# Softplus on three engines: the positive part moves to ScalarE, the subtraction to GpSimd

## The chip, the core and the metric

The kernel runs on one core of a Trainium2 chip. The core has five engines that run beside each other and wait for each other through semaphores: TensorE (PE in the profile; its weight loads are PEld), VectorE (DVE), ScalarE (ACT), GpSimd (POOL) and SyncE (SP), which here only issues DMAs. The metric is the device time of one execution in microseconds, the median of several runs.

## The reference, cut to what matters

A graph convolution over 8192 nodes is followed by a Mamba block (a state-space scan) over the same 8192 rows, both with a residual:

```python
x = x + matmul(adj, matmul(layernorm(x), weight)) + bias
h = layernorm(x) @ W_fc1.T + b_fc1
xz = h @ W_in.T                      # u and z, 1024 channels each
u = silu(conv4(u)); dbc = u @ W_xproj.T
dt, B, C = split(dbc)                # 32, 16, 16
delta = softplus(dt @ W_dt.T + b_dt) # 1024 channels
h = exp(delta * A) * h + (delta * u) * B     # for every row in turn
y = (sum(h * C) + u * D) * silu(z)
x = x + (y @ W_out.T) @ W_fc2.T + b_fc2
```

The change concerns `softplus` alone. Before and after, it is computed as max(x, 0) + log(1 + e) - c, where e = exp(-|x|), and c = ((1 + e) - 1) - e is the rounding error of the sum 1 + e (to first order what the logarithm has to be corrected by).

## The kernel before, in words

The rows are cut into 32 chunks of 256 (`T`). A chunk has 64 slots: 8 groups of 128 channels (`d`) times 8 pairs of states (`np_`). In each slot VectorE does one scan (L860, 128x512, two states) and the product of the slot before with C (L869). All other work is laid beside these slots by hand: constants such as `AT_SP` and `AT_FIX` name the slot in which each engine does a piece, so the order on every engine is fixed. Chunk n runs its scans while the pieces of chunk n+1 (layer norm, projections, convolution, the first softplus) and the graph product of chunk n+2 run beside them. A loop body holds two chunks, `h` = 0 and 1; here a chunk is called even or odd by its number, and the loop body starts anew before every even one.

Per chunk, GpSimd makes 32 `bx` (delta*u*B for two slots, L459), adds the carried state to their heads (L466), and halves 20 pairs of products (L474). ScalarE makes the decays (`exps`, two exponentials a slot into PSUM, L605), reads PSUM results into SBUF, and copies the spread rows B and C (`read_bc`, L738) from PSUM. TensorE does the graph product (`gnn`, L1074: 128 products a chunk, each two recorded matmuls), the projections, the sums over states (L1094) and the spread of B and C (L1238).

The graph product of a chunk is laid into slots 10 to 63 and 0 to 4 by `gnn_schedule`: it gives each slot so many of the 128 products that TensorE's work per slot keeps pace with VectorE's, whose cost per slot `vector_work` estimates. In slot 8 VectorE adds bias and residual to the finished product (`read_gnn`, L849, tile `x1n`); TensorE's next step is the mean over it (slot 9, L1143).

Softplus is done for two channel groups at a time (g = 0 to 3, 128x512). ScalarE's part (`softplus`, L693) stands in slots `AT_SP` = 51, 3, 15, 24: |x|, exp(-|x|) into `spa`, 1 + e into `spw`, log(1 + e) into `spl`. VectorE's part stands in slots `AT_FIX` = 54, 6, 18, 38: `correct` (L911) makes c in `spw`, and a scan later, in the slot after, `rectify` (L917) makes max(x, 0) - c in `delta`. GpSimd's part (`softplus`, L489) stands in slots `AT_ADD` = 56, 8, 20, 40: it adds `spl` to `delta`, multiplies by u (`du`, L498), and three slots later scales the carried state (L507). ScalarE takes the decay of the carried state from the finished delta one slot after `AT_ADD` (`cut_off`, L713). The part g = 0 belongs to the chunk that comes next. The semaphores are `sp_act` (ScalarE's steps), `sp_dve` (VectorE's two steps) and `sp_pool` (GpSimd's).

Of the kernel before, what the change touches and what calls it, by code (L numbers as in the profile page):

```python
# [9 lines left out]
ALU = mybir.AluOpType  # L10
ACT = mybir.ActivationFunctionType
# [11 lines left out]
E = DI // P  # L23
# [74 lines left out]
AT_FIX = (54, 6, 18, 38)  # L98
# [13 lines left out]
def count(s, h, per, n):  # L112

    return s * (2 * per) + (h * per + n)
# [32 lines left out]
def vector_work(i):  # L147

    w = 4.0
    w += 2.2 * (i in AT_SKIP) + 1.5 * (i - 1 in AT_SKIP) + 1.5 * (i == AT_STORE) + 2.2 * (i == AT_GREAD)  # L150
    w += 1.5 * (i in (AT_MEAN + 1, AT_XN))
    w += 2.6 * (i in AT_FIX) + 1.9 * (i - 1 in AT_FIX)
    return w


# [17 lines left out]
def graph_mamba_program(nc, adj_g, x_tok, x_fm, gnn_w, w_fc1, w_in_t, w_out, w_fc2_t, w_xp_t, w_dt_t,  # L173
# [11 lines left out]
    with ExitStack() as ctx:  # L185
        def sb(name, shape, dt=F32):
            return ctx.enter_context(nc.sbuf_tensor(name, shape, dt))
# [4 lines left out]
        def sem(name):  # L192
            return ctx.enter_context(nc.semaphore(name))
# [11 lines left out]
        delta = sb("delta", [P, E, T])  # L205
# [6 lines left out]
        spa = sb("spa", [P, 2 * T])  # L212
        sq = spa[:, :].rearrange("p (f t) -> p f t", f=FH)
        spw = sb("spw", [P, 2 * T])
        spl = sb("spl", [P, 2 * T])
# [83 lines left out]
        x_read = sem("x_read")  # L299
        sp_act = sem("sp_act")  # L300
        sp_dve = sem("sp_dve")
        sp_pool = sem("sp_pool")
        exp_done = sem("exp_done")
        bx_raw = sem("bx_raw")
# [122 lines left out]
        def _(pool):  # L427
# [61 lines left out]
            def softplus(s, h, g, i):  # L489

                dl = delta[:, 2 * g:2 * g + 2, :].rearrange("p a t -> p (a t)")
                if i == AT_ADD[g]:
                    pool.wait_ge(sp_dve, count(s, h, E, 2 * g + 2))
                    pool.wait_ge(sp_act, count(s, h, 2 * E, 4 * g + 4))
                    pool.tensor_tensor(dl, dl, spl[:, :], ALU.add).then_inc(sp_pool, 1)  # L495
                if i == AT_ADD[g] + 1:
                    pool.wait_ge(sp_pool, count(s, h, E, 2 * g + 1))
                    pool.tensor_tensor(du[:, 2 * g:2 * g + 2, :].rearrange("p a t -> p (a t)"), dl,  # L498
                                       u[:, h, 2 * g:2 * g + 2, :].rearrange("p a t -> p (a t)"),
                                       ALU.mult).then_inc(sp_pool, 1)  # L500
                if i == AT_ADD[g] + 3:
                    pool.wait_ge(h0_decay, count(s, h, E, 2 * g + 2))
                    if not (isinstance(s, int) and s == 0 and h == 0):
                        pool.wait_ge(st_done, count(s, h, SLOTS, (2 * g + 2) * PAIRS - SLOTS))
                    else:
                        pool.wait_ge(st_zero, 2)
                    pool.tensor_tensor(h0[:, 2 * g:2 * g + 2, :], h0[:, 2 * g:2 * g + 2, :], state[:, 2 * g:2 * g + 2, :],  # L507
                                       ALU.mult).then_inc(h0_done, 1)
# [33 lines left out]
        def _(act):  # L542
# [66 lines left out]
            def pieces(s, h, i):  # L609

                if i == AT_HOLD:
# [4 lines left out]
                    for f in range(FH):  # L616
                        ins = act.activation(hold[:, h, f, :], x1n[:, f, :], ACT.Identity,
                                             bias=cols[:, C_B2 + f:C_B2 + f + 1])
                    ins.then_inc(held, 1)
                if i == AT_MEAN + 2:  # L620
                    act.wait_ge(ln_xc, count(s, h, 1, 1))
                    if not (isinstance(s, int) and s == 0 and h == 0):

                        act.wait_ge(sp_dve, count(s, h, E, -5))
                    act.activation(sq[:, :, :], xc[:, :, :], ACT.Square).then_inc(ln_sq, 1)
                if i == AT_RSTD:
                    act.wait_ge(p_mm, count(s, h, GROUPS, G_VAR + 1))
# [4 lines left out]
                for g in range(E // 2):  # L632
                    if i == AT_UREAD[g]:
# [5 lines left out]
                        for a in range(2):  # L639
                            e = 2 * g + a  # L640
                            act.activation(uraw[:, e, HIST:HIST + T], m_bank[in_bank(G_U[g])][:, a * T:(a + 1) * T], ACT.Identity,  # L641
                                           bias=bcin[:, e:e + 1]).then_inc(u_raw, 1)
                    if i == AT_CREAD[g]:
                        act.wait_ge(p_mm, count(s, h, GROUPS, G_C[g] + 1))
                        for a in range(2):
                            e = 2 * g + a
                            act.activation(u[:, h, e, :], m_bank[in_bank(G_C[g])][:, a * T:(a + 1) * T], ACT.Identity,  # L647
                                           bias=cols[:, C_CONVB + e:C_CONVB + e + 1]).then_inc(u_conv, 1)
                    if i == AT_ZREAD[g]:
                        act.wait_ge(p_mm, count(s, h, GROUPS, G_Z[g] + 1))  # L650
                        for a in range(2):
                            e = 2 * g + a
                            act.activation(z[:, h, e, :], m_bank[in_bank(G_Z[g])][:, a * T:(a + 1) * T], ACT.Identity,
                                           bias=bcin[:, E + e:E + e + 1]).then_inc(z_raw, 1)
# [38 lines left out]
            def softplus(s, h, g, i):  # L693

                if i == AT_SP[g]:


                    c = count(s, h, 2 * E, 4 * g)
                    act.wait_ge(x_read, count(s, h, E, 2 * g + 2))
                    again = not (isinstance(s, int) and s == 0 and h == 0 and g == 0)  # L700
                    if again:
                        act.wait_ge(sp_dve, count(s, h, E, 2 * g))
                    x2 = delta[:, 2 * g:2 * g + 2, :].rearrange("p a t -> p (a t)")
                    act.activation(spa[:, :], x2, ACT.Abs).then_inc(sp_act, 1)
                    act.wait_ge(sp_act, c + 1)
                    act.activation(spa[:, :], spa[:, :], ACT.Exp, scale=-1.0).then_inc(sp_act, 1)
                    act.wait_ge(sp_act, c + 2)
                    act.activation(spw[:, :], spa[:, :], ACT.Identity, bias=1.0).then_inc(sp_act, 1)  # L708
                    if again:
                        act.wait_ge(sp_pool, count(s, h, E, 2 * g - 1))  # L710
                    act.activation(spl[:, :], spa[:, :], ACT.Ln, bias=1.0).then_inc(sp_act, 1)

            def cut_off(s, h, g, i):  # L713
# [69 lines left out]
        def _(dve):  # L783
# [95 lines left out]
            def gate(s, h, k, following):  # L879

                dve.wait_ge(y_skip, count(s, h, E, 2 * k + 2))
                dve.wait_ge(silu_done, count(s, h, 2, 2))
                if k == 0:
                    dve.wait_ge(u_hist, count(s, h, 1, 1 + following))
                    if not (isinstance(s, int) and s == 0 and h == 0):
                        dve.wait_ge(o_mm, count(s, h, 1, 0))
                y = m_bank[Y_BANK[k]][:, :].rearrange("p (a t) -> p a t", a=2)
                dve.tensor_tensor(y2[:, 2 * k:2 * k + 2, :], y, z[:, h, 2 * k:2 * k + 2, :], ALU.mult).then_inc(y_done, 1)  # L888
# [9 lines left out]
            def pieces(s, h, i):  # L898

                if i == AT_MEAN + 1:  # L900
                    dve.wait_ge(p_mm, count(s, h, GROUPS, G_MEAN + 1))
                    if not (isinstance(s, int) and s == 0 and h == 0):
                        dve.wait_ge(split, count(s, h, SPLITS, 0))
                    m = m_bank[in_bank(G_MEAN)][:, 0:T].unsqueeze(1).to_broadcast([P, FH, T])
                    dve.tensor_tensor(xc[:, :, :], x1n[:, :, :], m, ALU.subtract).then_inc(ln_xc, 1)
                if i == AT_XN:
                    dve.wait_ge(ln_rstd, count(s, h, 1, 1))
                    r = m_bank[in_bank(G_VAR)][:, T:2 * T].unsqueeze(1).to_broadcast([P, FH, T])
                    dve.tensor_tensor(xc[:, :, :], xc[:, :, :], r, ALU.mult).then_inc(ln_xn, 1)
# [4 lines left out]
                dve.scalar_tensor_tensor(spw[:, :], spw[:, :], -1.0, spa[:, :], ALU.add,  # L914
                                         ALU.subtract).then_inc(sp_dve, 1)

            def rectify(s, h, g):  # L917

                dve.wait_ge(sp_dve, count(s, h, E, 2 * g + 1))
                x2 = delta[:, 2 * g:2 * g + 2, :].rearrange("p a t -> p (a t)")  # L920
                dve.scalar_tensor_tensor(x2, x2, 0.0, spw[:, :], ALU.max, ALU.subtract).then_inc(sp_dve, 1)  # L921

            def first_step(s, h, i, before, following):


                for g in range(E // 2):
                    if i == AT_FIX[g]:
                        if g > 0:
                            correct(s, h, g)
                        elif following:  # L930
                            correct(s + h, 1 - h, g)
                for k in range(E // 2):
                    if i == AT_SKIP[k]:
                        if k < 2:
                            add_skip(s, h, k)
                        elif before:
                            add_skip(s - 1 + h, 1 - h, k)

            def second_step(s, h, i, before, following):

                for g in range(E // 2):
                    if i == AT_FIX[g]:
                        if g > 0:
                            rectify(s, h, g)
                        elif following:
                            rectify(s + h, 1 - h, g)
                for k in range(E // 2):
                    if i == AT_SKIP[k]:
                        if k < 2:
                            gate(s, h, k, following)  # L950
                        elif before:
                            gate(s - 1 + h, 1 - h, k, True)
# [25 lines left out]
            for i in range(SLOTS):  # L978
                pieces(0, 0, i)
                if i == AT_FIX[0]:  # L980
                    correct(0, 0, 0)
                    rectify(0, 0, 0)
            iteration(0, before=False)
            with dve.Fori(1, n_sup - 1) as s:
                iteration(s)
# [360 lines left out]
```

## Time and profile before

| | us |
|---|---|
| median of 3 runs | 4651.93 (4649.81 to 4658.04) |
| profiled execution | 4642.1 |
| its span | 4640.3 |

| engine | busy us | share of the span |
|---|---|---|
| TensorE | 4294.8 | 93% |
| VectorE | 4116.9 | 89% |
| GpSimd | 3830.2 | 83% |
| ScalarE | 3496.0 | 75% |

The span runs from the first to the last instruction of the profiled execution. The share of an engine is its busy time over the whole span; what a stage is limited by has to be read from that stage: which engine pauses there, and what its last wait was for. An instruction's idle time "before it" is that of its engine, and the arrow names what ended it. The mean granted clock of TensorE is 0.958 of its full speed.

### The profile page before, as it was taken

To read this page: it belongs to the slowest core of one execution; us is meant where nothing else is said; L and a number is where in the kernel's file an instruction comes from. 1 tells how busy PE (TensorE), PEld (TensorE's weight loads), DVE (VectorE), ACT (ScalarE), POOL (GpSimd) and SP (SyncE) were. 2 spreads that over 40 slices of the span, in tenths; PEclk is the share of its full clock that TensorE was granted. 3 is DMA by queue.
4 is the path that set the end of the run, shared out by engine and by line. 5 is a ranking of instruction groups with operands and counts; after the bars stand their busy time and mean duration, and the time that the engine had idled before them with its cause. 6 is when DMAs were issued, how large, how long until landed. Compare 5 with 4: busy or idle time off the path is not lost.

```text
span 4640.3 us, 86685 instructions
## 1 busy us (share of the span) xinstructions
PE 4294.8 (93%) x22400; PEld 3649.0 (79%) x22400; DVE 4116.9 (89%) x5136; ACT 3496.0 (75%) x9388; POOL 3830.2 (83%) x3211
## 2 busy tenths in 40 slices
PE   7989999999999999999999999999999999999974
PEld 6878888787888878788787878878787887878753
DVE  6029999898999989899998989999998998999999
ACT  2048878787887878788787878878787887878885
POOL 1039889888988989898898989988898988989997
PEclk9899999999999999999999999999999999999976
DMA  6444333344443334343333434333343433344300
GB/s 238 151 149 141 127 123 123 111 151 132 138 131 113 127 115 151 129 141 128 111 128 119 151 125 145 124 115 123 124 151 122 144 123 118 121 128 150 103 1 5
DMA packets 311109, 585.93 MB, mean 126 GB/s; under 512 B 34736, under 2 KB 34992, under 8 KB 309968
## 3 DMA queue, kind: packets, MB, share of 16 engines
q1 hardware_dynamic: 310480, 578.99, 38.2%
q8 instruction: 218, 3.57, 0.3%
q14 instruction: 411, 3.37, 0.2%
HBM read 562.08 MB, written 16.78 MB: 125 GB/s over the span
## 4 chain that ended last, share of the span: by engine, by line
PE 57%; DVE 14%; POOL 11%; issue 11%; ACT 5%; DVEq 1%; DMA 1%; ACTq 0%; POOLq 0%; SPq 0%
PE g L1074 21%; PE m L1175 9%; PE y L1094 8%; PE m L1202 8%; POOL bx L459 8%; DVE hx L860 8%; PE m L1127 3%; ACT bc L738 3%; DVE pr L869 2%; PE m L1224 2%; POOL pr L474 1%; ACT hx L605 1%; PE m L1143 1%; PE m L1119 1%; PE m L1238 1%
## 5 line engine op out<-in xcount | busy, mean ns | idle before, releaser
L860 DVE TENSOR_TENSOR_SCAN hx<-hx,bx 128x512 f32<-128x512 f32 x2048 | 2492.5, 1217 | 104.4 <-ACT hx L605 57.7
L459 POOL TENSOR_TENSOR bx<-du,bc 128x1024 f32<-128x1024 f32 x1024 | 2450.2, 2393 | 61.7 <-ACT bc L738 29.4
L1074 PE MATMUL g<-adj_sb,sup_sb 128*128 128x256 f32 x8192 | 1942.3, 382 | 2.2 <-DVE x1n L849 1.1
L605 ACT ACTIVATE hx<-delta,a_neg 128x256 f32<-128x256 f32 x4096 | 1789.8, 469 | 66.1
L1074 PEld LDWEIGHTS g<-adj_sb,sup_sb 128*128 128x128 f32 x8192 | 1510.0, 191 | 207.0 <-issue 20.6
L869 DVE TENSOR_TENSOR pr<-hx,bc 128x512 f32<-128x512 f32 x2048 | 1376.8, 672 | 112.8 <-PE y L1094 112.8
L1094 PE MATMUL y<-ident,pr 128*128 128x128 f32 x5632 | 785.8, 283 | 148.6 <-issue 73.4
L1094 PEld LDWEIGHTS y<-ident,pr 128*128 128x128 f32 x5632 | 688.6, 146 | 254.1 <-issue 109.7
L474 POOL TENSOR_TENSOR pr<-pr 128x512 f32<-128x512 f32 x640 | 813.3, 1271 | 1.3 <-DVE pr L869 1.0
L601 ACT ACTIVATE state<-hx 128x2 f32<-128x2 f32 x2044 | 338.1, 165 | 560.8 <-DVE pr L869 536.1
L1202 PE MATMUL m<-xc,wc 128*128 128x256 f32 x2048 | 486.0, 380 | 1.1 <-ACT uraw L641 1.1
L1175 PE MATMUL m<-uraw,taps 128*128 128x256 f32 x2048 | 463.3, 378 | 0.0
L1175 PEld LDWEIGHTS m<-uraw,taps 128*128 128x128 f32 x2048 | 385.0, 189 | 53.2
L1202 PEld LDWEIGHTS m<-xc,wc 128*128 128x128 f32 x2048 | 380.3, 191 | 48.5 <-ACT uraw L641 1.8
L738 ACT ACTIVATE bc<-m 128x512 f32<-128x512 f32 x512 | 283.5, 585 | 139.3 <-PE m L1238 138.4
L466 POOL TENSOR_TENSOR bx<-bx,h 128x4 f32<-128x4 f32 x1024 | 228.7, 223 | 155.4 <-POOL bx L459 14.8
L1127 PE MATMUL m<-uraw,wo 128*128 128x256 f32 x1024 | 275.2, 418 | 1.0 <-DVE uraw L888 1.0
L495 POOL TENSOR_TENSOR delta<-delta,spl 128x512 f32<-128x512 f32 x128 | 162.8, 1272 | 118.8 <-DVE delta L921 116.6
L1127 PEld LDWEIGHTS m<-uraw,wo 128*128 128x128 f32 x1024 | 210.6, 213 | 33.7 <-DVE uraw L888 1.2
L1238 PE MATMUL m<-xs,pick 96*128 96x256 bf16 x1024 | 194.5, 283 | 36.4 <-ACT bc L738 23.4
L445 POOL TENSOR_TENSOR uraw<-uraw,one 128x24 f32<-128x24 f32 x32 | 7.4, 230 | 253.6 <-ACT u L647 253.6
L914 DVE SCALAR_TENSOR_TENSOR spw<-spw,spa 128x512 f32<-128x512 f32 x128 | 147.4, 1152 | 62.8 <-ACT spw L708 62.8
(96 smaller groups left out, 3144.4 us busy)
## 6 DMA issues: line engine op xcount, KB each, us to landing
adj_sb<-adj_g SPq DMA_DIRECT2D x1024, 256.0 KB, 2.9
sup_sb<-support SPq DMA_DIRECT2D x1024, 256.0 KB, 3.4
delta<-x_tok SPq DMA_DIRECT2D x16, 512.0 KB, 3.7
support<-ysb SPq DMA_DIRECT2D x16, 512.0 KB, 2.9
xin<-x_fm SPq DMA_DIRECT2D x32, 256.0 KB, 2.6
out<-ob SPq DMA_DIRECT2D x32, 256.0 KB, 2.0
bc<-w_in_t SPq DMA_DIRECT2D x2, 2048.0 KB, 11.8
bx<-w_out SPq DMA_DIRECT2D x2, 1024.0 KB, 9.8
```

The costliest lines, as they stand in the source:

```text
L459: pool.tensor_tensor(bx[:, k:k + 2, :].rearrange("p s (a t) -> p (s a) t", a=2), v, bc[:, 0, np_:np_ + 2, :].rearrange("p s (a t) -> p (s ...
L474: pool.tensor_tensor(lo, lo, hi, ALU.add).then_inc(pr_halved, 2)
L601: act.activation(state[:, dl, 2 * nl:2 * nl + 2], last, ACT.Copy).then_inc(st_done, 1)
L605: ins = act.activation(hx_bank[i % HX_RING][:, a * T:(a + 1) * T], delta[:, d, :], ACT.Exp, scale=a_neg[:, n:n + 1])
L738: act.activation(bc[:, w, np_, :], m_bank[in_bank(G_BC + n)][:, :], ACT.Copy).then_inc(bc_done, 1)
L860: dve.tensor_tensor_scan(hx, hx, bx[:, i % BX_RING, :], 0.0, ALU.mult, ALU.add).then_inc(scan_done, 1)
L869: dve.tensor_tensor(pr[:, i % PR_RING, :], hx_bank[i % HX_RING][:, :], bc[:, 1, np_, :], ALU.mult).then_inc(pr_done, 1)
L1074: ins = pe.matmul(g_bank[:, f * T:(f + 1) * T], sup_sb[:, r % RING, kt % KL * F + f * P:kt % KL * F + (f + 1) * P], adj_sb[:, r % RING, kt ...
L1094: ins = pe.matmul(y_bank[:, b * P:(b + 1) * P], pr[:, i % PR_RING, a * T + b * P:a * T + (b + 1) * P], ident[:, :], is_transpose=True, sta ...
L1127: ins = pe.matmul(m_bank[O_BANK][:, f * T:(f + 1) * T], wo[:, d, f * P:(f + 1) * P], y2[:, d, :], start=(n == 0), stop=(d == E - 1), skip_ ...
L1175: ins = pe.matmul(m_bank[in_bank(G_C[g])][:, a * T:(a + 1) * T], taps[:, e * TAPS + j, :], uraw[:, e, j:j + T], start=(j == 0), stop=(j == ...
L1202: ins = pe.matmul(m_bank[in_bank(n)][:, a * T:(a + 1) * T], wc[:, f, e * P:(e + 1) * P], xc[:, f, :], start=(f == 0), stop=(f == FH - 1))
```

## The change

ScalarE makes the positive part in place with one more function (Relu), between exp(-|x|) and 1 + e. VectorE keeps `correct` and loses `rectify`. GpSimd adds the logarithm as soon as ScalarE is done, then waits for `correct` and for its own addition, and subtracts c. The new semaphore `sp_sum` counts the additions; `sp_dve` now counts one step for each g. ScalarE's wait for GpSimd's part of the g before stands ahead of 1 + e (which overwrites `spw`) and no longer only ahead of the logarithm. `vector_work` loses the weight 1.9 of the slot after each correction, so `gnn_schedule` gives another distribution of the products.

```diff
-    w += 2.6 * (i in AT_FIX) + 1.9 * (i - 1 in AT_FIX)
+    w += 2.6 * (i in AT_FIX)
...
+        sp_sum = sem("sp_sum")
...
                 if i == AT_ADD[g]:
-                    pool.wait_ge(sp_dve, count(s, h, E, 2 * g + 2))
                     pool.wait_ge(sp_act, count(s, h, 2 * E, 4 * g + 4))
-                    pool.tensor_tensor(dl, dl, spl[:, :], ALU.add).then_inc(sp_pool, 1)
+                    pool.tensor_tensor(dl, dl, spl[:, :], ALU.add).then_inc(sp_sum, 1)
+                    pool.wait_ge(sp_dve, count(s, h, E // 2, g + 1))
+                    pool.wait_ge(sp_sum, count(s, h, E // 2, g + 1))
+                    pool.tensor_tensor(dl, dl, spw[:, :], ALU.subtract).then_inc(sp_pool, 1)
...
                     if again:
-                        act.wait_ge(sp_dve, count(s, h, E, 2 * g))
+                        act.wait_ge(sp_dve, count(s, h, E // 2, g))
                     x2 = delta[:, 2 * g:2 * g + 2, :].rearrange("p a t -> p (a t)")
                     act.activation(spa[:, :], x2, ACT.Abs).then_inc(sp_act, 1)
                     act.wait_ge(sp_act, c + 1)
                     act.activation(spa[:, :], spa[:, :], ACT.Exp, scale=-1.0).then_inc(sp_act, 1)
+                    act.activation(x2, x2, ACT.Relu)
                     act.wait_ge(sp_act, c + 2)
-                    act.activation(spw[:, :], spa[:, :], ACT.Identity, bias=1.0).then_inc(sp_act, 1)
                     if again:
                         act.wait_ge(sp_pool, count(s, h, E, 2 * g - 1))
+                    act.activation(spw[:, :], spa[:, :], ACT.Identity, bias=1.0).then_inc(sp_act, 1)
                     act.activation(spl[:, :], spa[:, :], ACT.Ln, bias=1.0).then_inc(sp_act, 1)
...
-            def rectify(s, h, g):
-
-                dve.wait_ge(sp_dve, count(s, h, E, 2 * g + 1))
-                x2 = delta[:, 2 * g:2 * g + 2, :].rearrange("p a t -> p (a t)")
-                dve.scalar_tensor_tensor(x2, x2, 0.0, spw[:, :], ALU.max, ALU.subtract).then_inc(sp_dve, 1)
-
...
-                for g in range(E // 2):
-                    if i == AT_FIX[g]:
-                        if g > 0:
-                            rectify(s, h, g)
-                        elif following:
-                            rectify(s + h, 1 - h, g)
```

## Rows read from the trace of the kernel before

**Rows 1.** Stages (us; PE, PEld, DVE, ACT, POOL; clock): odd chunk 13, last chunk.

```profile
2068.00:2204.00 136.00, 131.67 (x701) 112.01 (x700) 125.65 (x153) 111.26 (x301) 121.44 (x101) 0.97 0.41 134
...
4501.00:4626.00 125.00, 60.92 (x266) 48.36 (x266) 124.27 (x148) 81.62 (x232) 112.64 (x92) 0.61 0.01 3
```

**Rows 2.** Waits of TensorE, 576 to 4238 us: us, times, longest.

```profile
PE m L1143 <- DVE x1n L849: 92.9, 27, 4.1
PE y L1094 <- issue: 73.4, 13, 6.1
PE m L1238 <- ACT bc L738: 15.4, 27, 0.9
```

**Rows 3.** Groups by line, whole span: count, busy us, mean ns, idle us before.

```profile
L1074 PE MATMUL g<-adj_sb,sup_sb 128*128 128x256 f32 x8192 | 1942.3, 382 | 2.2 <-DVE x1n L849 1.1 <-DMA sup_sb<-support 1.0
...
L495 POOL TENSOR_TENSOR delta<-delta,spl 128x512 f32<-128x512 f32 x128 | 162.8, 1272 | 118.8 <-DVE delta L921 116.6
...
L921 DVE SCALAR_TENSOR_TENSOR delta<-delta,spw 128x512 f32<-128x512 f32 x128 | 114.6, 895 | 0.0
...
L711 ACT ACTIVATE spl<-spa 128x512 f32<-128x512 f32 x128 | 78.5, 613 | 0.0
...
L659 ACT ACT_TABLE_LOAD x32 | 41.1, 1283 | 0.6
```

**Rows 4.** Timeline of VectorE, odd chunk, slots 6 and 7: start us, us.

```profile
2083.25 0.68 DVE L914 SCALAR_TENSOR_TENSOR spw<-spw,spa 128x512 f32<-128x512 f32 x1
...
2085.77 0.93 DVE L921 SCALAR_TENSOR_TENSOR delta<-delta,spw 128x512 f32<-128x512 f32 x1
2086.62 0.68 DVE L888 TENSOR_TENSOR uraw<-m,z 128x512 f32<-128x512 f32 x1
```

**Rows 5.** Timeline of TensorE, odd chunk, the mean in slot 9.

```profile
2090.45 2.08 PE L1143 MATMUL m<-x1n,ones 128*128 128x256 f32 x4 [3.41 <-DVE x1n L849]
```

**Rows 6.** Timeline of VectorE, even chunk, slots 6 and 7.

```profile
2223.99 0.68 DVE L914 SCALAR_TENSOR_TENSOR spw<-spw,spa 128x512 f32<-128x512 f32 x1
...
2226.50 0.67 DVE L921 SCALAR_TENSOR_TENSOR delta<-delta,spw 128x512 f32<-128x512 f32 x1
```

**Rows 7.** Timeline of GpSimd, even chunk, slots 5 to 8.

```profile
2221.26 2.37 POOL L459 TENSOR_TENSOR bx<-du,bc 128x1024 f32<-128x1024 f32 x1 [2.16 <-DVE hx L860]
2223.77 0.20 POOL L466 TENSOR_TENSOR bx<-bx,h 128x4 f32<-128x4 f32 x1
2227.26 1.27 POOL L495 TENSOR_TENSOR delta<-delta,spl 128x512 f32<-128x512 f32 x1 [3.28 <-DVE delta L921]
```

**Rows 8.** Timeline of GpSimd and VectorE, even chunk, slot 38.

```profile
2288.84 1.27 POOL L474 TENSOR_TENSOR pr<-pr 128x512 f32<-128x512 f32 x1
...
2288.92 1.74 DVE L914 SCALAR_TENSOR_TENSOR spw<-spw,spa 128x512 f32<-128x512 f32 x1
```

**Rows 9.** Timeline of GpSimd, ScalarE, TensorE, odd chunk, slots 55 to 60.

```profile
2185.55 2.87 POOL L459 TENSOR_TENSOR bx<-du,bc 128x1024 f32<-128x1024 f32 x1
...
2191.40 1.27 POOL L495 TENSOR_TENSOR delta<-delta,spl 128x512 f32<-128x512 f32 x1
2192.75 1.28 POOL L498 TENSOR_TENSOR du<-delta,u 128x512 f32<-128x512 f32 x1
...
2192.71 0.51 ACT L718 ACTIVATE h<-a_neg,delta 128x16 f32<-128x16 f32 x2 [0.78 <-POOL delta L495]
...
2195.37 0.39 PE L1238 MATMUL m<-xs,pick 96*128 96x256 bf16 x2 [0.47 <-ACT bc L738]
```

**Rows 10.** Groups by line, VectorE, the last chunk.

```profile
L921 DVE SCALAR_TENSOR_TENSOR delta<-delta,spw 128x512 f32<-128x512 f32 x3 | 4.9, 1632 | 0.0
```

**Rows 11.** Stages after the mean, odd and even chunk, clock third from last.

```profile
2090.00:2095.00 5.00, 4.54 (x11) 3.65 (x12) 5.00 (x8) 3.31 (x11) 4.26 (x5) 0.50 0.14 52
2231.00:2236.00 5.00, 5.00 (x29) 4.51 (x30) 5.00 (x7) 2.85 (x10) 4.20 (x4) 1.00 0.19 57
```

**Rows 12.** Timeline of GpSimd, odd chunk, slot 6.

```profile
2083.34 2.81 POOL L459 TENSOR_TENSOR bx<-du,bc 128x1024 f32<-128x1024 f32 x1
```

More of the change, by code:

```diff
@@ L622, in pieces @@
                     if not (isinstance(s, int) and s == 0 and h == 0):
-                        act.wait_ge(sp_dve, count(s, h, E, -5))
+                        act.wait_ge(sp_dve, count(s, h, E // 2, -2))
                     act.activation(sq[:, :, :], xc[:, :, :], ACT.Square).then_inc(ln_sq, 1)
@@ L981, in _ @@
                     correct(0, 0, 0)
-                    rectify(0, 0, 0)
             iteration(0, before=False)
```

## Prediction

> **What bounds the kernel now.** The busy shares come first on the page: the four engines differ too little, and a share over the whole span doesn't say who waits for whom. So I read one chunk as a stage [rows 1]: in 136.00 us TensorE is busy 131.67, VectorE 125.65, GpSimd 121.44, ScalarE 111.26. Then the waits of TensorE alone, over the 27 chunks from 576 to 4238 us [rows 2]. There the reader sees what decides: in 3662 us TensorE waits 92.9 us, once a chunk (27 times), for `x1n`, which VectorE makes out of the finished graph product; 73.4 us for its own instructions where the loop body of two chunks starts again ("issue"); and 15.4 us for ScalarE's copies `bc`. The rest is nothing beside these. From the mean at slot 9 to slot 59 TensorE runs without a pause, in a written order, so what VectorE, GpSimd or ScalarE gain there is only a longer wait for TensorE. Two stretches are open to this change: slots 4 to 8, where VectorE alone sets when `x1n` comes, and slots 56 to 62, where the first softplus of the next chunk is finished and the `bc` copies start.
>
> **The change part by part.** *Removed from VectorE:* 128 `rectify`, 114.6 us busy in all, mean 895 ns [rows 3]. Four a chunk, in slots 7, 19, 39 and 55. Three of them lie beside a TensorE that never stops. The one in slot 7 is on the path. In an odd chunk it starts at 2085.77 and the next instruction at 2086.62 [rows 4], so 0.85 us go, and TensorE's wait for `x1n`, 3.41 us there [rows 5], gets shorter by as much. In an even chunk it takes 0.67 us [rows 6]; with the same overlap of 0.08 at its end, 0.59 go.
>
> *GpSimd's addition no longer waits for VectorE.* GpSimd sat idle 116.6 us ahead of it, all told [rows 3], but that idle time is off TensorE's path, so I enter nothing for it. What it brings is a new meeting. In the even chunk GpSimd has caught up: its `bx` starts at 2221.26, released by VectorE's scan, then the small addition on the heads at 2223.77, 0.20 long, and then it waits 3.28 us for the rectify [rows 7]. Now the addition follows at once, at 2223.97 at the latest, and VectorE's `correct` starts at 2223.99 [rows 6]. The two don't run beside each other: at 2288.84 a GpSimd operation of 1.27 us had begun 0.08 us before a `correct`, and that one took 1.74 us instead of 0.68 [rows 8, 6]. With a few hundredths between them, `correct` of slot 6 would end about 1.14 us later (the 1.06 of that row, and a little more because the addition starts closer to it), and with the 0.59 gone `x1n` of an even chunk comes 0.55 us later than before. Bounds: 0.59 gained, if VectorE begins first; 0.55 lost. I take the loss: 0.02 to 0.07 us ahead is near the 0.08 of the row.
> The Trainium skill ("SBUF — State Buffer", section "Who interferes with whom") has this as a rule: a VectorE instruction with two SBUF inputs and a GpSimd one that reads SBUF exclude each other for the whole instruction, and the one that issues first wins. The trace agrees (1.74 us against 0.68 [rows 8, 6]). By that rule the change takes away a wait that kept the two apart.
>
> *Added to GpSimd:* one subtraction of 128x512 in each softplus. Its twin, the addition, takes 1272 ns [rows 3], and a successor that needs its result started 1.35 us after it (2191.40 to 2192.75 [rows 9]). Four a chunk make 5.4 us. In slots 8, 20 and 40 that is hidden: the waiting for rectify is there to fill, and TensorE needs nothing of it soon. In slot 56 it is not: ScalarE's decay waits for the finished delta (0.78 us at 2192.71), the `bc` copies stand behind it in ScalarE's order, and TensorE's spread behind those (0.47 us at 2195.37) [rows 9]. Late by: 1.35 for the subtraction, 0.5 for the Relu, which ScalarE does ahead of the split that GpSimd waits for (613 ns for its like [rows 3], some of it in a gap), less 0.5, since no rectify holds up the `bx` at 2185.55 any more (2.87 us against 2.37 [rows 9, 7]). That is 1.35. Early by: the rectify of slot 39, whose loss moves VectorE, and ScalarE behind it, ahead by 0.82 us in the mean (895 ns less the overlap [rows 3]); and the plan of the graph product. With the weight 1.9 gone from the slots after a correction, that plan puts two products fewer into slot 19 and spreads them; worked out with the new weights, one product fewer has been done from slot 19 to 35, where VectorE waits for TensorE's sums. A product is two recorded matmuls, 0.47 us (1942.3 us for 8192 [rows 3]). Together 1.29. So the tail moves by +0.1 us a chunk; bounds -0.5 (TensorE's own order allows no more than the one product) and +1.35 (nothing comes early).
>
> *Added to ScalarE:* 128 Relu, 613 ns each at most, 78 us. Over the chunk ScalarE has 25 us to spare [rows 1]; the one in slot 51 is in the tail above, the one in slot 3 ends before `correct` of slot 6 asks for its inputs, the others lie beside TensorE.
> Relu needs its function in ScalarE's loaded tables. The Trainium skill ("ScalarE: Activation LUTs", section "Table sets: the hidden batching unit") says that cheap functions, relu among them, are in every set; by that no load is added. No run here shows a Relu.
>
> *The ends.* The last chunk has no graph product and VectorE is busy 124.27 of 125 us [rows 1]: here the rectifies are on the path. Its three took 4.9 us [rows 10], of which 1.8 is work (0.6 each) and the rest waiting for GpSimd, which may fall on another instruction; I take 3. The first softplus of all runs with nothing beside it: plus 1.35 and 0.5, less 0.6, 1.2 us. Ends: -1.8.
>
> **Sum.** 15 odd chunks at -0.85 = -12.8; 15 even chunks at +0.55 = +8.3; the tail 30 times +0.1 = +3; ends -1.8. Total -3.3 us. The profiled execution took 4642.1 us (span 4640.3 and 1.8 around it); it would take 4639. The median of the three runs, 4651.9, is 9.8 above the profiled one, so there I forecast 4648. A difference of 0.2%, 9.3 us, is about what a measurement here can tell from nothing. So: no measurable change.
>
> **The rivals.** *The path keeps its relief (faster).* If `correct` isn't held up in even chunks: 30 chunks at -0.72 in the mean, -22 us. And the wait for `x1n` falls from 3.41 to 2.6 us: after it TensorE's granted clock stood at 0.50 in the odd chunk, 11 matmuls in 5 us, and at 1.00 in the even one, 29 matmuls [rows 11]. Five microseconds at half speed cost 2.5; if the clock holds in ten of the 15 odd chunks, 25 us more. With ends and tail 4603 to 4630; 4610 as its time. For it: the even chunk kept its clock after its wait. Against: GpSimd is busy 121 us of 136 [rows 1], so a `correct` rarely meets an idle GpSimd.
> *A `correct` behind a `bx` (slower).* In the odd chunk `correct` starts at 2083.25, 0.09 us ahead of the next `bx` [rows 4, 12]. If GpSimd comes a tenth of a microsecond sooner against VectorE, that `bx` of 2.37 us goes first and `x1n` is 2.3 us later: 15 times 2.3 = 34 us. It decides from that 0.1 us on, so I give it half the odd chunks, 17 us; with the tail at +0.5 instead of +0.1 (12 us) that is 4648 + 29 = 4677, and 4676 as its time; with all chunks 4694. For it: in slot 6 of the odd chunk GpSimd runs with no wait at all. Against: both move with TensorE.
> *The wait only changes its name.* If the subtraction waits for `correct` as the addition did for rectify, GpSimd gains nothing, and nothing is lost: 4650.
> *Relu loads a table.* Two loads of 1283 ns [rows 3] for each of 128: 4652 + 328 = 4980. The rule above speaks against it.
>
> **How the numbers follow.** Forecast 48%, with an own range of 4634 to 4662; faster rival 25%; slower rival 20%; the wait renamed 4%; the table 3%. Of the forecast's 48, 30 lie within 0.2%, 15 below, 3 above. Faster: 15 + 25 = 40. Same: 30 + 4 = 34. Slower: 3 + 20 + 3 = 26. The range, 4606 to 4680, reaches past the own times of both rivals and leaves out their far ends and the table.
>
> **What would show it.** TensorE's wait before the mean: about 2.6 us in odd chunks and 3.7 in even ones if I am right; 2.6 in both for the faster rival; over 5 in odd ones for the slower. `correct` of slot 6 in even chunks: some 1.8 us instead of 0.68. ScalarE's wait for the finished delta in slot 57 and TensorE's for `bc`: within 0.3 us of before; a microsecond more would make the tail the bound. GpSimd's addition without its wait, the subtraction without one of its own, except in slot 20. A half clock in other chunks than before could move the sum by more than any term of it, and would make me wrong without one of the steps being so.

## The result, and the profile after

The changed kernel takes 4634.24 us (median of 5 runs, 4628.57 to 4638.44), the kernel before 4651.01 beside it (5 runs, 4649.72 to 4658.04): a ratio of 0.9959, 95% interval 0.9946 to 0.9971. It is faster by 0.4%, some 17 us, where the forecast was no measurable change. The two profiled executions lie nearer to each other, 4642.1 and 4634.34 us: that of before was 8.9 us under its median. So the traces can explain 7.8 of the 16.8 us.

The busy line of the page of the changed kernel:

```profile
PE 4277.5 (92%) x22400; PEld 3631.8 (78%) x22400; DVE 4027.3 (87%) x5008; ACT 3542.9 (76%) x9516; POOL 3961.4 (86%) x3339
```

VectorE has lost 89.6 us and GpSimd has gained 131.2, so the two now stand almost level. TensorE has lost 17.3 us with the same 22400 matmuls: a first sign of the clock.

Waits of TensorE in the same stretch as [rows 2]: us in total, times, longest.

```profile
PE m L1134 <- DVE x1n L853: 83.9, 27, 3.6
PE y L1085 <- issue: 68.9, 13, 5.8
PE m L1229 <- ACT bc L742: 31.2, 27, 1.2
```

The wait for `x1n` fell by 9.0 us, that for the `bc` copies doubled (+15.8), the one at the loop's start fell by 4.5. Waits alone have not made the kernel faster.

Groups by line, whole span: count, busy us, mean ns, idle us before and what ended it.

```profile
L498 POOL TENSOR_TENSOR delta<-delta,spw 128x512 f32<-128x512 f32 x128 | 162.7, 1271 | 24.7 <-DVE spw L918 8.2
L495 POOL TENSOR_TENSOR delta<-delta,spl 128x512 f32<-128x512 f32 x128 | 162.7, 1271 | 0.1
L710 ACT ACTIVATE delta<-delta 128x512 f32<-128x512 f32 x128 | 78.6, 614 | 0.0
L662 ACT ACT_TABLE_LOAD x32 | 41.1, 1283 | 0.6
```

The addition no longer waits at all (0.1 us against 116.6 [rows 3]). The subtraction costs what its twin costs, 1271 ns, Relu 614. The table loads number 32 to a line as before: Relu brings none.

The timeline of VectorE, GpSimd and TensorE around slot 6 and the mean, odd chunk 13 (start us, us), beside [rows 4, 5, 12]:

```profile
2079.90 0.75 DVE L918 SCALAR_TENSOR_TENSOR spw<-spw,spa 128x512 f32<-128x512 f32 x1
...
2078.82 1.27 POOL L475 TENSOR_TENSOR pr<-pr 128x512 f32<-128x512 f32 x1
2080.06 2.80 POOL L460 TENSOR_TENSOR bx<-du,bc 128x1024 f32<-128x1024 f32 x1
...
2086.30 1.13 PE L1134 MATMUL m<-x1n,ones 128*128 128x256 f32 x4 [2.61 <-DVE x1n L853]
```

The reader sees `correct` (L918) begin at 2079.90, while GpSimd's halving (L475) runs until 2080.09: it ends about 0.07 us later than alone. The `bx` begins 0.16 us after `correct` and so comes second, as in [rows 12]. TensorE's wait is 2.61 us instead of 3.41.

The same place in the even chunk after it, beside [rows 6, 7]:

```profile
2217.16 0.20 POOL L467 TENSOR_TENSOR bx<-bx,h 128x4 f32<-128x4 f32 x1
2217.30 1.27 POOL L495 TENSOR_TENSOR delta<-delta,spl 128x512 f32<-128x512 f32 x1
2219.20 1.27 POOL L498 TENSOR_TENSOR delta<-delta,spw 128x512 f32<-128x512 f32 x1 [0.63 <-DVE spw L918]
...
2217.37 1.75 DVE L918 SCALAR_TENSOR_TENSOR spw<-spw,spa 128x512 f32<-128x512 f32 x1
...
2224.78 1.80 PE L1134 MATMUL m<-x1n,ones 128*128 128x256 f32 x4 [3.61 <-DVE x1n L853]
```

Here the addition (L495) starts 0.07 us ahead of `correct`, which takes 1.75 us instead of 0.68. TensorE waits 3.61 us.

The tail of odd chunk 13, beside [rows 9]:

```profile
2175.03 0.61 ACT L710 ACTIVATE delta<-delta 128x512 f32<-128x512 f32 x1
2175.55 0.61 ACT L714 ACTIVATE spw<-spa 128x512 f32<-128x512 f32 x1
...
2176.20 0.83 DVE L918 SCALAR_TENSOR_TENSOR spw<-spw,spa 128x512 f32<-128x512 f32 x1 [0.19 <-ACT spw L714]
...
2181.49 2.36 POOL L460 TENSOR_TENSOR bx<-du,bc 128x1024 f32<-128x1024 f32 x1
2184.15 1.27 POOL L495 TENSOR_TENSOR delta<-delta,spl 128x512 f32<-128x512 f32 x1
2185.56 1.28 POOL L498 TENSOR_TENSOR delta<-delta,spw 128x512 f32<-128x512 f32 x1
2186.92 1.27 POOL L501 TENSOR_TENSOR du<-delta,u 128x512 f32<-128x512 f32 x1
...
2186.87 0.51 ACT L722 ACTIVATE h<-a_neg,delta 128x16 f32<-128x16 f32 x2 [1.50 <-POOL delta L498]
...
2189.49 0.39 PE L1229 MATMUL m<-xs,pick 96*128 96x256 bf16 x2 [1.16 <-ACT bc L742]
```

Relu (L710) has pushed 1 + e (L714) back, and `correct` (L918) now waits 0.19 us for it. From L495 to L501 the three GpSimd operations run on end: the subtraction stands where the product with u stood. ScalarE now waits 1.50 us for the finished delta (0.78 before), TensorE 1.16 us for `bc` (0.47 before).

Stages (us; busy of PE, PEld, DVE, ACT, POOL; granted clock third from last): five microseconds after the mean, then the whole odd chunk, beside [rows 11, 1]; then chunks 4 to 28 together.

```profile
2086.00:2091.00 5.00, 4.70 (x28) 4.25 (x29) 5.00 (x7) 3.23 (x11) 4.86 (x5) 1.00 0.14 52
2064.00:2197.00 133.00, 128.41 (x696) 109.57 (x694) 122.81 (x150) 111.79 (x302) 125.89 (x105) 1.00 0.41 136
840.75:4231.25 3390.50, 3200.15 (x16994) 2728.91 (x16993) 3094.27 (x3725) 2739.18 (x7373) 3083.81 (x2575) 0.98 0.40 129
```

Chunks 4 to 28 of the kernel before:

```profile
845.85:4238.57 3392.72, 3208.98 (x16982) 2739.55 (x16981) 3159.80 (x3825) 2699.65 (x7267) 2979.51 (x2474) 0.97 0.40 129
```

After the shorter wait the clock stays at 1.00 (28 matmuls in 5 us) where it stood at 0.50 (11). Added up over the 12 odd chunks from 5 to 27, the stretches at 0.50 that begin around the mean (6 us before it to 12 after) last 61 us before and 14 now; over the 13 even ones, whose wait has grown, 24 and 34. Over the 25 chunks TensorE is busy 8.8 us less; its waits there add up to 6.6 more (`x1n` -6.4, loop start -4.5, `bc` +14.5, the variance's input +3.0). That leaves -2.2 us for 25 chunks. The rest of the 7.8 us: the first scan comes 2.4 later, chunks 0 to 3 are 7.5 shorter (the waits before the mean 2.7 us instead of 4.0 in three of them, and the clock), the end 0.5. The profiled gain is thus TensorE's shorter busy time, which goes with the higher clock, and the first chunks'; what the shorter waits give, the longer tail takes.

### The profile page after: what moved, and what is told of

It is laid out like the page before. It is cut to its first block, busy times and chain, and to the rows that moved or that the text cites. A ratio compares the mean times of both kernels' runs of the same rounds, so it can differ in the third digit from the quotient of the medians.

```text
span 4632.5 us, 86842 instructions
## 1 busy us (share of the span) xinstructions
PE 4277.5 (92%) x22400; PEld 3631.8 (78%) x22400; DVE 4027.3 (87%) x5008; ACT 3542.9 (76%) x9516; POOL 3961.4 (86%) x3339
## 4 chain that ended last, share of the span: by engine, by line
POOL 39%; PE 25%; issue 20%; DVE 8%; ACT 6%; POOLq 1%; DMA 1%; DVEq 0%; ACTq 0%; SPq 0%
POOL bx L460 30%; PE g L1065 8%; DVE hx L864 4%; PE m L1166 4%; PE y L1085 3%; PE m L1193 3%; POOL pr L475 3%; ACT bc L742 3%; POOL delta L495 2%; PE m L1118 2%; ACT hx L608 2%; POOL bx L467 1%; POOL du L501 1%; DVE pr L873 1%; POOL delta L498 1%
## 5 line engine op out<-in xcount | busy, mean ns | idle before, releaser
L475 POOL TENSOR_TENSOR pr<-pr 128x512 f32<-128x512 f32 x640 | 813.9, 1272 | 3.0 <-issue 3.0
L1118 PE MATMUL m<-uraw,wo 128*128 128x256 f32 x1024 | 265.4, 406 | 0.8 <-DVE uraw L892 0.8
L918 DVE SCALAR_TENSOR_TENSOR spw<-spw,spa 128x512 f32<-128x512 f32 x128 | 148.2, 1158 | 68.9 <-ACT spw L714 68.9
L1229 PEld LDWEIGHTS m<-xs,pick 96*128 96x128 bf16 x1024 | 84.5, 101 | 143.0 <-ACT bc L742 121.2
```

The lines of the kernel that those rows point to most:

```text
L475: pool.tensor_tensor(lo, lo, hi, ALU.add).then_inc(pr_halved, 2)
L1118: ins = pe.matmul(m_bank[O_BANK][:, f * T:(f + 1) * T], wo[:, d, f * P:(f + 1) * P], y2[:, d, :], start=(n == 0), stop=(d == E - 1), skip_ ...
```

## The experiments

Theory A was: TensorE's wait before the mean, and the clock after it, make the gain; the tail takes part of it back. Rival B: the new plan of the graph product makes it. Each kernel was timed beside the kernel before; ratios are to that, with 95% intervals. Waits are TensorE's, before the mean unless said otherwise.

**The plan alone, and the softplus alone.** The kernel before with one weight changed:

```diff
-    w += 2.6 * (i in AT_FIX) + 1.9 * (i - 1 in AT_FIX)
+    w += 2.6 * (i in AT_FIX)
```

> The kernel before with the new weight alone: the softplus as it was, only the graph product is laid out anew. Theory A (the gain of 16.8 us comes from the rectify that is gone ahead of the graph product's reading in slot 7, and from the clock behind it): TensorE's wait before the mean stays at 3.1 us in even and 3.4 to 3.9 in odd chunks, and the time within 5 us of before, 4646 to 4656. Theory B (the new layout of the graph product brings the gain): 4634.

Measured 4663.44 us, ratio 1.0017 (1.0008 to 1.0026): slower, so B falls. But A had not expected the odd chunks' wait to grow either. Odd chunk 9 of this kernel, timeline:

```profile
1541.49 2.47 DVE L914 SCALAR_TENSOR_TENSOR spw<-spw,spa 128x512 f32<-128x512 f32 x1
...
1541.05 2.37 POOL L459 TENSOR_TENSOR bx<-du,bc 128x1024 f32<-128x1024 f32 x1
...
1550.21 2.07 PE L1143 MATMUL m<-x1n,ones 128*128 128x256 f32 x4 [4.93 <-DVE x1n L849]
```

The `bx` starts 0.44 us ahead of `correct`, which takes 2.47 us; the wait is 4.93. So it was in 8 of the 12 odd chunks from 5 to 27. This is the slower rival of the prediction, brought about by moving a few products.

The changed kernel with that weight put back (the same edit the other way round):

> The changed kernel with the old weight 1.9 put back, so that the graph product is laid out as before and only the softplus is moved. Theory A: 4634 within 5 us, waits before the mean of 2.6 us in odd and 3.6 in even chunks as in the changed kernel. Theory B: back at 4646 to 4656.

Measured 4643.08 us, 0.9973 (0.9964 to 0.9983), between the two theories. Even waits are 3.6 us as expected, odd ones 3.06: `correct` starts 0.62 us behind the start of the halving instead of 1.08 and takes 1.20. The plan alone costs, and with the change it may help (0.9959 against 0.9973, the intervals overlap): it sets by some tenths of a microsecond how the engines meet in slot 6. In the tail it costs. Odd chunk 13 of old_plan, timeline:

```profile
2187.76 1.27 POOL L495 TENSOR_TENSOR delta<-delta,spl 128x512 f32<-128x512 f32 x1
...
2193.10 0.39 PE L1229 MATMUL m<-xs,pick 96*128 96x256 bf16 x2 [0.73 <-ACT bc L742]
```

TensorE waits 0.73 us here and 1.16 with the new plan; over the stretch of [rows 2] the waits for `bc` add up to 22.2 us against 31.2.

**One group in the new way, and all but one.** The kernel before with the new order for g = 1 only, cut to its core, and its opposite, slot7_kept, with `OLD = (1,)` and the new weight:

```diff
+OLD = (0, 2, 3)
...
+                    if g in OLD:
+                        pool.wait_ge(sp_rec, nth(OLD, s, h, g))
+                        pool.wait_ge(sp_act, count(s, h, 2 * E, 4 * g + 4))
+                        pool.tensor_tensor(dl, dl, spl[:, :], ALU.add).then_inc(sp_pool, 1)
+                    else:
...
+                    if g not in OLD:
+                        act.activation(x2, x2, ACT.Relu)
...
+                for g in OLD:
+                    if i == AT_FIX[g]:
+                        if g > 0:
+                            rectify(s, h, g)
```

> The kernel before with only the second softplus of a chunk (g = 1, the one of slots 3 to 9) done in the new way, the other three and the weight as before. Theory A: the waits of 2.6 us in odd and 3.6 in even chunks, the clock of odd chunks at 0.99 to 1.00, and the tail of the chunk as before; as the tail costs the changed kernel some 0.5 us a chunk more than before, this one is faster than it: 4615 to 4630. Theory B: 4651.

Measured 4622.97 us, 0.9938 (0.9925 to 0.9950). Its waits, 576 to 4238 us:

```profile
PE m L1165 <- DVE x1n L871: 85.3, 27, 3.6
PE m L1260 <- ACT bc L760: 15.8, 27, 1.0
```

The wait for `x1n` is nearly that of the changed kernel, the wait for `bc` that of before: as A expected, the gain of the change without its tail.

> The changed kernel with the second softplus (g = 1) left in the old way and the other three in the new one. Theory A: the waits before the mean at 3.1 us in even and 3.4 to 3.9 in odd chunks, the clock of odd chunks at 0.975 again, the tail's loss of some 0.5 us a chunk left alone: 4655 to 4670. Theory B: 4634.

Measured 4643.31 us, 0.9975 (0.9966 to 0.9984): the waits were as A said (3.1 and 3.5 us; 28.9 us for `bc`), the time was not. The clock of the runs tells why in part. At a mean granted clock of 0.958 and 0.959 two of the eleven took 4654.83 and 4652.62 us, which is where before stands; four at 0.964 or 0.965 took 4637.91 to 4644.17, two at 0.966 4636.36 and 4639.48. Before had 0.957 to 0.961. So the faster runs are those with the higher clock. The trace is of the run at 4652.62 us: that the faster ones waited as long is likely, but not shown, and why the clock holds more often here stays open.

**Is it slot 7 of VectorE, or what GpSimd and ScalarE do?** slot7_alone with an instruction of the same kind in the place of rectify:

```diff
+                if i == AT_FIX[1]:
+                    x2 = u[:, h, 2:4, :].rearrange("p a t -> p (a t)")
+                    dve.scalar_tensor_tensor(scr[:, :], x2, 0.0, x2, ALU.max, ALU.subtract)
```

> slot7_alone with an instruction on VectorE in the place of the removed rectify: the same kind and size, on two inputs that nobody waits for, its result read by nobody. Theory A: TensorE's wait before the mean grows by the 0.6 to 0.85 us that it takes, to 3.3 to 3.9 us in odd and 4.2 in even chunks, the half clock after it comes back in odd chunks, and the time with it: 4648 to 4660. Rival F (the gain lies in GpSimd's or ScalarE's order, not in VectorE's slot 7): 4620 to 4630.

Measured 4676.41 us, 1.0066 (1.0052 to 1.0080). That is slower than A had said too (4648 to 4660). Rival F falls: one instruction on VectorE in slot 7 costs all of the gain and more. The waits are 3.8 us in odd and 4.9 in even chunks, the latter 0.7 over what I expected. The timeline of slots 6 and 7 of even chunk 8 shows why:

```profile
1411.39 1.76 DVE L937 SCALAR_TENSOR_TENSOR spw<-spw,spa 128x512 f32<-128x512 f32 x1
1414.99 1.37 DVE L966 SCALAR_TENSOR_TENSOR scr<-u 128x512 f32<-128x512 f32 x1
...
1414.54 1.27 POOL L484 TENSOR_TENSOR pr<-pr 128x512 f32<-128x512 f32 x1
```

`correct` (L937) meets the addition, and in slot 7 the filler (L966) meets a halving (L484): 1.37 us, where the rectify of even chunks had taken 0.67 [rows 6].

**The meeting in slot 6 taken out.** One wait ahead of the addition, in the changed kernel and then in slot7_alone:

```diff
                 if i == AT_ADD[g]:
+                    if g == 1:
+                        pool.wait_ge(sp_dve, count(s, h, E // 2, g + 1))
                     pool.wait_ge(sp_act, count(s, h, 2 * E, 4 * g + 4))
```

> The changed kernel with one wait more: for g = 1 GpSimd's addition waits for VectorE's correct, so the two can't meet in slot 6 of even chunks. Theory A: correct there 0.68 us instead of 1.8, TensorE's wait before the mean 2.5 us instead of 3.6 in even chunks, 15 times 1.1 us and some half clock less: 4610 to 4618. Rival E: 4634.

Measured 4613.95 us, 0.9932 (0.9920 to 0.9944): A. Its waits:

```profile
PE m L1136 <- DVE x1n L855: 72.5, 28, 2.8
PE m L1231 <- ACT bc L744: 31.1, 27, 1.2
```

`correct` takes 0.68 us in all even chunks, the wait there is 2.54 us. The change had let an addition start that nobody needed yet, and that cost 1.07 us in every even chunk.

> The kernel with the new way for g = 1 alone (slot7_alone), and in it GpSimd's addition put behind the wait for VectorE's correct, ahead of which it stood. Theory A (the wait ahead of the mean and the clock behind it make the time): in even chunks correct of slot 6 takes 0.68 us again, TensorE's wait before the mean there falls from 3.6 to 2.5 us, in odd chunks it stays at 2.6: 30 chunks at the short wait, 15 times 1.1 us less and less half clock: 4598 to 4612. Rival E (a short wait in even chunks is worth nothing, since what is gained there is waited for at the loop's start): 4620 to 4626 as slot7_alone.

Measured 4620.34 us, 0.9943 (0.9929 to 0.9956): no better than slot7_alone. Even chunks wait 2.5 us as expected, but in 9 of 12 odd ones `correct` took 2.57 to 2.62 us, since the `bx` was 0.3 us ahead; the wait is 4.5 us in those. What the even chunks won, the odd ones lost. Rival E's number came, not its reason.

**The tail in the old way.** The changed kernel, its new weight included, with the selection by `OLD` of slot7_alone set otherwise (shown against that one):

```diff
-OLD = (0, 2, 3)
+OLD = (0,)
```

> The changed kernel with the softplus of the next chunk (g = 0, slots 51 to 56) left in the old way, the other three in the new one. Theory A: TensorE's wait for the bc copies falls from 31 us (27 waits, 1.2 us each) back to 16, the waits before the mean stay at 2.6 and 3.6 us: 4615 to 4622. Rival G (the tail is not on the path, what is late there is caught up elsewhere): 4634.

Measured 4661.01 us, 1.0034 (1.0022 to 1.0046): far from A, worse than G. The wait for `bc` did fall, to 12.2 us. But in all 12 odd chunks:

```profile
1540.23 2.53 DVE L936 SCALAR_TENSOR_TENSOR spw<-spw,spa 128x512 f32<-128x512 f32 x1
...
1539.85 2.36 POOL L468 TENSOR_TENSOR bx<-du,bc 128x1024 f32<-128x1024 f32 x1
...
1548.41 1.20 PE L1165 MATMUL m<-x1n,ones 128*128 128x256 f32 x4 [4.39 <-DVE x1n L871]
```

The `bx` is 0.38 us ahead of `correct`, which ends 0.55 us after it; the wait is 4.39 us. It looks as if GpSimd, with 1.4 us less to do in the tail, came to slot 6 sooner. If that meeting is the whole reason for the loss, a wait that holds this `bx` back must turn the loss into a gain:

```diff
+                    if i == AT_ADD[1]:
+                        pool.wait_ge(sp_dve, count(s, h, E // 2, 2))
                     if i % 2 == 0:
                         if i + BX_AHEAD < SLOTS:
                             unit_pair(s, h, i + BX_AHEAD)
```

> tail_old, with GpSimd's bx of its slot 8 (and what is behind it) put behind a wait for VectorE's correct of slot 6. Theory A (tail_old was slow since that bx of 2.4 us starts 0.4 us ahead of correct in odd chunks and holds it to 2.5 us): correct takes at most 0.8 us in odd and 0.7 in even chunks, TensorE's waits before the mean are 2.6 and 2.5 us instead of 4.4 and 3.6, and with the wait for the bc copies at 12 us, as there, the ratio to before is 0.987 to 0.992. Rival G (the tail isn't on the path, and the old way for g = 0 costs the time by itself): still slower than before, ratio 1.000 or more.

Measured 4583.6 us (5 runs, 4580.87 to 4585.74), 0.9846 (0.9833 to 0.9859): 1.5% faster than before and the fastest kernel of the study. Its waits, and odd chunk 9 in its timeline:

```profile
PE m L1167 <- DVE x1n L873: 71.2, 28, 2.5
PE m L1262 <- ACT bc L762: 12.7, 27, 0.5
```

```profile
1524.51 0.68 DVE L938 SCALAR_TENSOR_TENSOR spw<-spw,spa 128x512 f32<-128x512 f32 x1
...
1525.35 2.37 POOL L468 TENSOR_TENSOR bx<-du,bc 128x1024 f32<-128x1024 f32 x1 [0.83 <-DVE spw L938]
...
1530.85 1.13 PE L1167 MATMUL m<-x1n,ones 128*128 128x256 f32 x4 [2.54 <-DVE x1n L873]
```

GpSimd stands still 0.83 us for `correct`, and that is cheap: the wait before the mean is 2.54 us in odd and even chunks alike. The gain went beyond the range I gave.

The same wait in slot7_alone:

> slot7_order with that wait of GpSimd ahead of its bx of slot 8 in place of the one ahead of the addition. Theory A (slot7_order brought nothing since in odd chunks the bx starts 0.3 us ahead of correct): waits before the mean of 2.6 us in odd chunks instead of 4.5 and 2.5 in even ones, ratio to before 0.987 to 0.992. Rival H (GpSimd, held back, is late with later bx): 0.994 as slot7_order, and VectorE waits for bx.

Measured 4599.2 us, 0.9876 (0.9861 to 0.9891): A. `correct` takes 0.68 us in 10 of 12 odd chunks (halvings, which the wait doesn't hold back, meet it in the other two). Beside tail_old_guard it lacks the new way for g = 2 and 3 and the new plan.

**Can the subtraction stay on GpSimd in the tail?** after_order with g = 0 two slots earlier in GpSimd's order:

```diff
-AT_ADD = (56, 8, 20, 40)
+AT_ADD = (54, 8, 20, 40)
```

> after_order with GpSimd's addition and subtraction of g = 0 two slots earlier in its order (AT_ADD 54 for 56; the product with u and the decay move along). Theory A (the tail is on the path, and its lateness is the subtraction in GpSimd's order, not ScalarE's Relu): TensorE's wait for the bc copies falls from 1.15 to about 0.5 us a chunk, 30 times 0.65 is 20 us less than after_order: ratio to before 0.987 to 0.990. Rival H (GpSimd has no room: the bx of the next slots come late, VectorE waits for them instead): 0.993 or more.

Measured 4617.97 us, 0.9923 (0.9910 to 0.9937): no gain over after_order. Odd chunk 9, timeline:

```profile
1637.06 0.51 ACT L724 ACTIVATE h<-a_neg,delta 128x16 f32<-128x16 f32 x2 [2.14 <-POOL delta L500]
...
1642.26 0.39 PE L1231 MATMUL m<-xs,pick 96*128 96x256 bf16 x2 [1.09 <-ACT bc L744]
```

The delta is done 2.65 us earlier against TensorE's order, but ScalarE's decay moved along, and ScalarE now stands still 2.14 us in an earlier place, ahead of the exponentials; TensorE still waits 1.09 us for `bc`. The experiment had moved two things. The next one moves the decay back (and takes the wait of tail_old_guard in place of after_order's):

```diff
+AT_CUT = (57, 9, 21, 41)
...
-                if i == AT_ADD[g] + 1:
+                if i == AT_CUT[g]:
                     act.wait_ge(sp_pool, count(s, h, E, 2 * g + 1))
```

> early54 with ScalarE's decay back in its slot 57 (in early54 it had moved along to 55, and ScalarE stood still ahead of the exponentials of the next slots), the scaling of the carried state with it, and with the wait ahead of the bx of slot 8 as in tail_old_guard. All four softplus are in the new way. Theory A (the tail was late by the subtraction's place in GpSimd's order and nothing else): delta is done 2.6 us earlier, nobody waits for it in slot 57, TensorE waits 0.5 us for the bc copies, and the ratio to before is that of tail_old_guard, 0.983 to 0.987. Rival H (GpSimd has no room for the subtraction ahead of slot 62): the bx of slots 58 to 62 come late, VectorE waits for them, TensorE's wait for the copies stays at 1 us or more: 0.990 or more.

Measured 4618.69 us, 0.9924 (0.9910 to 0.9937): rival H, though `bc` is in time. Waits of TensorE (first two lines) and VectorE:

```profile
PE y L1088 <- POOL pr L476: 17.7, 28, 0.9
PE m L1232 <- ACT bc L745: 12.7, 27, 0.5
...
DVE hx L867 <- POOL bx L468: 52.7, 27, 2.0
```

And the tail of odd chunk 9 in its timeline:

```profile
1639.40 1.27 POOL L499 TENSOR_TENSOR delta<-delta,spw 128x512 f32<-128x512 f32 x1
1640.76 1.27 POOL L502 TENSOR_TENSOR du<-delta,u 128x512 f32<-128x512 f32 x1
1641.99 2.37 POOL L461 TENSOR_TENSOR bx<-du,bc 128x1024 f32<-128x1024 f32 x1
1644.50 0.20 POOL L468 TENSOR_TENSOR bx<-bx,h 128x4 f32<-128x4 f32 x1
...
1644.80 1.23 DVE L867 TENSOR_TENSOR_SCAN hx<-hx,bx 128x512 f32<-128x512 f32 x1 [1.96 <-POOL bx L468]
```

GpSimd goes from the subtraction (L499) to the heads (L468) without a pause, and VectorE's scan stands 1.96 us for them. Odd chunks then lose on top: `correct` of slot 6 stands behind a halving, 1.3 us in all 12, and the wait is 3.2 us. From slot 54 on GpSimd had no room for the subtraction in either of the two places tried; in tail_old_guard VectorE does the step, and the same stretch is free of both waits.

## Why the prediction was right or wrong

*What bounds.* Right in the main: where an experiment moved TensorE's waits in the two named stretches, slots 4 to 8 and 56 to 62, the time went with them. But early54_cut57 shows that GpSimd can set the second stretch too, and the gain of slot7_kept, whose faster runs have no trace, stays without a cause beyond their clock.

*Odd chunks, -0.85.* Right where it was read (3.41 to 2.61 us in chunk 13). Over the 12 odd chunks from 5 to 27 it is -1.05, for the step had taken one odd chunk for all: in half of them `correct` had taken 1.2 us behind a halving, with waits of 3.9 us. In the changed kernel it takes 0.73 to 0.80 in all.

*Even chunks, +0.55.* Right in mechanism and size: `correct` 1.75 us (1.8 foretold), the wait +0.47. What I did not weigh is that the loss could be had back for nothing: with one wait more on GpSimd the kernel is 0.7% faster than before instead of 0.4% (after_order).

*The tail, +0.1.* Wrong: 15.8 us over 27 chunks, +0.59 a chunk, inside the bounds; the waits for delta and `bc` in chunk 13 grew by 0.72 and 0.69 us, where I had written within 0.3. The subtraction cost what I said (1.41 us from start to start). The early terms are what failed. I counted 1.29 us for the rectify of slot 39 and the plan, and let Relu and the shorter `bx` cancel; from the start of the addition to the moment when TensorE runs dry it was 3.50 us before and is 4.18 now (chunk 13): 0.68 in all. The term with the wrong sign is the plan. With the old plan the same stretch is 4.61 us (2187.76 to 2192.37 in the rows of old_plan), so the softplus alone brought 1.11 us, more than the 0.82 foretold for slot 39, and the new plan, which was to add 0.47, took 0.43 away.

*GpSimd's subtraction "hidden" elsewhere.* Right for slots 8, 20 and 40 as far as TensorE is concerned. It waits for `correct` 0.63 us in slot 8 of the 13 even chunks from 4 to 28 (8.2 us in all) and nowhere in slot 20, where I had looked for a wait; so the rival of the renamed wait did not come about. But I had costed it by when it ends; that a GpSimd with less or more to do comes earlier or later to the meeting in slot 6 of the next chunk was not in the sum. tail_old and tail_old_guard show what it is worth (that the missing subtraction is what brought GpSimd forward there is the likely reason, not a measured one): without the subtraction in the tail the ratio rises from 0.9959 to 1.0034, and with the order made sure it falls from after_order's 0.9932 to 0.9846.

*Relu.* Right: no load, 614 ns.

*The ends, -1.8.* Wrong: the first scan is 2.4 us later (1.2 foretold), the last chunk gains 0.8 (3 foretold) and the work behind its last scan takes 1.1 more; but chunks 1 to 3, which I had not looked at by themselves, all behave like odd ones and gained the 7.5 us (chunk 0 gained nothing).

*The clock.* I named it as what could overturn the sum and left it out of it. It did: -8.8 us of TensorE's busy time in chunks 4 to 28, against a sum of waits of +6.6. That is the faster rival in part: the clock held in odd chunks, while the even ones lost what this rival had spared them. Where both were spared, in after_order, the ratio was 0.9932, some 4620 us on the scale of the forecast's 4651.9, between its 4610 and the top of its range. (That range is slightly off: the terms add up to 4606 to 4631, not 4603 to 4630.)

*The slower rival.* It did not happen here, but it can: with `bx` 0.3 to 0.46 us ahead, `correct` took 2.5 to 2.6 us and odd waits rose to 4.4 to 4.9, in plan_alone, slot7_order and tail_old, of which I had expected none to be slower for it. Its price was set too high: 2.3 us foretold, 1.5 (plan_alone) to 1.9 (slot7_order) more wait measured, as the `bx` has run for a while when `correct` comes.

*The forecast.* 4648 and "no measurable change" missed the direction; 4634.24 is inside the range, at the edge of the forecast's own. Faster had 40% of the chance, same 34; the likeliest single case was still the wrong one.

## What to carry to other kernels

Where two engines can hold each other up, what an edit adds or removes matters less than which of the two comes first at the few places on the critical path: look there for the instruction's own duration (0.68, 1.2, 1.75 or 2.5 us for one and the same `correct`), chunk by chunk, and not at one of them. Then make the order sure with a wait on the engine that has time, rather than leave it to tenths of a microsecond: here one wait that idles GpSimd for 0.8 us was worth more than the whole change. And work moved to an engine with free time on average is only free if it has room in the stretch in which it has to be done.

## What the runs showed of the hardware

A `correct` (two inputs in SBUF) and a GpSimd operation that reads SBUF hardly ran beside each other in the rows above; only 0.12 to 0.16 us at the end of the first one overlapped. With GpSimd 0.07 us ahead for 1.27 us `correct` took 1.75, 0.38 ahead for 2.36 us it took 2.53; with VectorE ahead by 0.16 it took 0.75 (a halving still ran) and the GpSimd operation 2.80 instead of 2.37. The Trainium skill ("SBUF — State Buffer", section "Who interferes with whom") says that issue order and not the shape of the operation decides who is blocked; the runs agree, and show that a few products moved elsewhere in the chunk (plan_alone) are enough to turn that order round.

The granted clock was not settled by the length of the wait. After 2.61 us it stayed at 1.00 in chunk 13 of the changed kernel, after waits of the same length in after_order the chunk's mean was 0.987 in 11 of the 12 odd chunks from 5 to 27; after 3.51 us (slot7_kept, odd chunk 11) it was 1.00. Over many chunks shorter waits went with a higher clock: 0.958 in the profiled execution before, 0.966 after, 0.969 in tail_old_guard. And between runs of one kernel the time goes with it: in slot7_kept from 4654.83 us at 0.958 to 4636.36 at 0.966.
